# Second attention in 64 by 64 array tiles, with 512-wide exponentials

### Which function is being tuned?

```python
def _L2_conv_ref(x, Wf, bf, Wg, bg, Wh, bh, Wv, bv, gamma):   # C = 64
    xf = x.reshape(b, c, N)                                   # N = 96 * 96 = 9216
    f = einsum('kc,bcn->bkn', Wf, xf) + bf                    # queries, C // 8 rows
    g = einsum('kc,bcn->bkn', Wg, xf) + bg                    # keys
    h = einsum('kc,bcn->bkn', Wh, xf) + bh                    # values, C // 2 rows
    A = softmax(einsum('bki,bkj->bij', f, g), axis=-1)
    o = einsum('bcj,bij->bci', h, A)
    o = einsum('kc,bcn->bkn', Wv, o) + bv
    return gamma * o.reshape(b, c, H, W) + x
```

### What was edited?

In the second attention every score, maximum and value product is cut into tiles of 64 rows by 64 columns of the array. Scores are made one key tile of 128 at a time, into three banks (0, 1, 2), two tiles ahead; the exponentials are 128 x 512. Maxima of the opposite row half are placed behind each tile's scores. The values of a tile are four products of 256 columns: halves of the keys by halves of the queries, into banks 3 and 4, one for each half of the keys. ScalarE copies both halves of the sums out and GpSimd adds them. The query projection is made for the two row halves apart, and the output projection shares a bank with the spread reciprocals. The ring of maxima moves to banks 5, 6 and 7 and picks the bank that comes free first. The first attention keeps its schedule.

```diff
+RINGS = (4, 5, 7), (5, 6, 7)
+HOLDS = {"max": 3, "queries": 5, "row": 4, "den": 4, "spread": 6}
+SBANKS = (0, 1, 2)
+SUMS = (3, 4)
+TILES = NKT
+SAHEAD = 2
+TSLOTS = 2 * SLOTS
+TAKE_AT, ROUND_TILE = 1, 2
...
-            return ps[:, RING[ring[key][0]], :]
+            att = int(len(key) > 1 and key[1] >= LCH)
+            return ps[:, RINGS[att][ring[key][0]], :]
...
+        OB2 = ps[:, SUMS[0]:SUMS[1] + 1, 0:QC // 2]
+        tprobs = probs[:, :, :].rearrange("p a (t q) -> p (a t) q", t=HV)
+        osb_parts = dsum[:, :].rearrange("p (r q) -> p r q", r=HV)
...
+            def join_halves(cg):
+                pool.wait_ge(o_taken, cg + 1)
+                pool.wait_ge(proj_out, cg + 1)
+                pool.tensor_tensor(osb[:, 0:QC // 2], osb_parts[:, 0, :], osb_parts[:, 1, :], ALU.add).then_inc(o_joined, 1)
...
+                def exponentials_of_tile(g):
+                    act.wait_ge(tile_scores, 2 * (g + 1))
+                    act.activation(tprobs[:, g % TSLOTS, :], ps[:, SBANKS[g % len(SBANKS)], :], ACT.Exp).then_inc(tile_probs, 1)
+                def take_halves(cg):
+                    act.wait_ge(sums_done, 4 * (cg - LCH + 1))
+                    wait(act, o_joined, cg - LCH)
+                    act.activation(osb_parts, OB2, ACT.Copy).then_inc(o_taken, 1)
...
-                        exponentials(cg * PAIRS + p)
-                        if p == 1 and cg > LCH:
-                            take_o(cg - 1)
-                        if p == KEEP_AT[1] and cg > LCH:
+                    for i in range(TILES):
+                        exponentials_of_tile((cg - LCH) * TILES + i)
+                        if i == TAKE_AT and cg > LCH:
+                            take_halves(cg - 1)
+                        if i == ROUND_TILE and cg < 2 * LCH - 2:
+                            round_queries(cg + 2)
+                        if i == 2 * KEEP_AT[1] and cg > LCH:
                             keep_reciprocals(cg - 1)
-                        if p == BIAS_AT[1] and cg > LCH:
+                        if i == 2 * BIAS_AT[1] and cg > LCH:
                             add_bias(cg - 1)
-                        if p == SHIFT_AT[1] and cg < 2 * LCH - 1:
+                        if i == 2 * SHIFT_AT[1] + 1 and cg < 2 * LCH - 1:
                             shift(cg + 1)
-                        if p == ROUND_AT and cg < 2 * LCH - 2:
-                            round_queries(cg + 2)
-                take_o(2 * LCH - 1)
+                take_halves(2 * LCH - 1)
...
             def attend1():
-                def scores(cg, p):
-                    pe.wait_ge(probs_ready, cg * PAIRS + p + 1)
-                    for t in range(2):
-                        mm = pe.matmul(ps[:, 2 * (p % 2) + t, :], KH[side(t), at(p * KT, KT)], QA[side(t), cg % QBUF, :],
-                                       start=True, stop=True)
-                    mm.then_inc(scores_ready, 1)
+                def scores(g):
+                    cg, (p, t), bank = LCH + g // TILES, divmod(g % TILES, HV), SBANKS[g % len(SBANKS)]
+                    if g % TILES == 0:
+                        pe.wait_ge(shift_ready, cg + 1)
+                    wait(pe, tile_probs, g + 1 - len(SBANKS))
+                    for half in range(HV):
+                        pe.matmul(ps[side(half), bank, :], KH[side(t), at(p * KT + C * half, C)], QA[side(t), cg % QBUF, :],
+                                  start=True, stop=True).then_inc(tile_scores, 1)
+                def maxima_of(cg, p, e):
+                    for to, v in steps_at(cg, p):
+                        if v == 0:
+                            pe.wait_ge(q_ready, to + 1)
+                        kc, qt = divmod(v, QT)
+                        bank = claim("max", to, v, e)
+                        for half in range(HV):
+                            pe.matmul(bank[side(half), :], QA[side(e), to % QBUF, at(qt * P + C * half, C)], KH[side(e), at(kc * QC, QC)],
+                                      start=True, stop=True).then_inc(max_ready[ring["max", to, v, e][0]], 1)
+                def values_of(g):
+                    cg, i = LCH + g // TILES, g % TILES
+                    pe.wait_ge(tile_probs, g + 1)
+                    if i == 0:
+                        wait(pe, o_taken, cg)
+                    for half in range(HV):
+                        for r in range(HV):
+                            mm = pe.matmul(ps[side(half), SUMS[r], 0:QC // 2], VX[side(r), i, :],
+                                           tprobs[side(r), g % TSLOTS, at(half * QC // 2, QC // 2)], start=i == 0, stop=i == TILES - 1)
+                            if i == TILES - 1:
+                                mm.then_inc(sums_done, 1)
                 def denominators(cg):
-                    pe.wait_ge(o_taken, cg + 1)
+                    pe.wait_ge(o_joined, cg - LCH + 1)
                     bank = claim("den", cg)
                     for qt in range(QT):
                         for i in range(HV):
-                            mm = pe.matmul(bank[side(i), qt:qt + 1], osb[:, qt * P + C * i:qt * P + C * i + C], col("den"),
+                            mm = pe.matmul(bank[side(i), qt:qt + 1], osb[:, at(qt % HV * P + C * i, C)], col(f"den{qt // HV}"),
                                            start=True, stop=True)
                     mm.then_inc(d_ready, 1)
+                def project_out_and_spread(cg):
+                    pe.wait_ge(rcol_ready, cg + 1)
+                    bank = claim("spread", cg)
+                    for i in range(HV):
+                        mm = pe.matmul(bank[side(i), QC // 2:QC], wt(f"wv{i}"), osb[:, 0:QC // 2], start=True, stop=True)
+                    mm.then_inc(proj_out, 1)
+                    for qt in range(QT // 2):
+                        for i in range(HV):
+                            part = i * QT // 2 + qt
+                            mm = pe.matmul(bank[side(i), qt * P:(qt + 1) * P], rcol[:, part:part + 1].broadcast_to([P, C]), ident,
+                                           start=True, stop=True)
+                    mm.then_inc(rden_ps, 1)
                 def chunk(cg, first, last):
-                    for p in range(PAIRS):
-                        if p + 1 < PAIRS:
-                            scores(cg, p + 1)
-                        elif not last:
-                            pe.wait_ge(shift_ready, cg + 2)
-                            scores(cg + 1, 0)
-                        if p == QUERIES_AT and cg < 2 * LCH - 2:
+                    begin = (cg - LCH) * TILES
+                    for i in range(TILES):
+                        p, t = divmod(i, HV)
+                        if begin + i + SAHEAD < LCH * TILES:
+                            scores(begin + i + SAHEAD)
+                        maxima_of(cg, p, 1 - t)
+                        if i > 0 or not first:
+                            values_of(begin + i - 1)
+                        if i == 0 and cg < 2 * LCH - 2:
                             project_queries(1, cg + 2)
-                        maxima(cg, p)
-                        if p > 0 or not first:
-                            values(cg - (p == 0), (p - 1) % PAIRS)
-                        if not first:
+                        if t == 1 and not first:
                             if p == DENOMINATOR_AT[1]:
                                 denominators(cg - 1)
                             if p == SPREAD_AT[1]:
-                                spread_reciprocals(cg - 1)
-                            if p == OUT_AT[1]:
-                                project_out(cg - 1)
-                        if p == ROW_AT[1] and not last:
+                                project_out_and_spread(cg - 1)
+                        if t == 1 and p == ROW_AT[1] and not last:
                             max_row(cg + 1)
...
-            def take_max(cg, v):
+            def take_max(cg, v, e):
                 kc, qt = divmod(v, QT)
-                for e in range(HV):
-                    b, _, n = ring["max", cg, v, e]
-                    dve.wait_ge(max_ready[b], n)
-                    dve.tensor_reduce(mxp[:, cg % 2, qt, at(HV * kc + e, 1)], bank_of("max", cg, v, e), AX.X,
-                                      ALU.max).then_inc(max_taken[b], 1)
+                b, _, _, n = ring["max", cg, v, e]
+                dve.wait_ge(max_ready[b], n)
+                dve.tensor_reduce(mxp[:, cg % 2, qt, at(HV * kc + e, 1)], bank_of("max", cg, v, e), AX.X,
+                                  ALU.max).then_inc(max_taken[b], 1)
```

More of the change, by code:

```diff
@@ L55 @@
 FRESH = 2
-FOLD_AT, DENOMINATOR_AT, KEEP_AT, RECIPROCAL_AT, OUT_AT, FINISH_AT = 4, (7, 4), (11, 7), (7, 4), (13, 9), 17
-SPREAD_AT, BIAS_AT, MAXIMA_AT = (9, 6), (16, 12), 30
+FOLD_AT, DENOMINATOR_AT, KEEP_AT, RECIPROCAL_AT, OUT_AT, FINISH_AT = 4, (7, 4), (11, 8), (7, 5), (13, 9), 17
+SPREAD_AT, BIAS_AT, MAXIMA_AT = (9, 7), (16, 12), 30
 QUERIES_AT, ROUND_AT, ROW_AT, SHIFT_AT = 18, 19, (31, 30), (33, 31)
-RING = (4, 5, 7)
+RINGS = (4, 5, 7), (5, 6, 7)
```

(149 more changed lines are left out.)

### What does the profiler show before the change?

How to read it: one execution, slowest core, us unless ns; L and a number is a source line. 1 busy time by engine, 2 the same in 40 slices (tenths; PEclk the granted TensorE clock), 3 DMA queues, 4 the chain that set the end, 5 groups by cost and what they waited for, 6 DMA issues and landing times. The chain is left out here.

```text
span 2771.0 us, 41119 instructions; the slowest of 8 cores (2737.1 to 2771.0 us)
## 1 busy us (share of the span) xinstructions
PE 2615.3 (94%) x15395; PEld 813.3 (29%) x15395; DVE 2302.3 (83%) x3704; ACT 1522.3 (55%) x1719; POOL 1165.8 (42%) x793
## 2 busy tenths in 40 slices
PE   6999999999999999999996769999999999999997
PEld 2333333333333333333334422222222222222224
DVE  6899999999999989999978868888888888888842
ACT  4454544454445445444552245666666666666674
POOL 4577777777777777777874700000000000000000
PEclk7999999999999999999988969999999999999998
DMA  1000000000000000000000000000000000000000
GB/s 55 1 1 1 1 1 1 1 1 1 1 1 1 1 1 1 1 1 1 1 2 1 1 1 1 1 1 1 1 1 1 1 1 1 1 1 1 1 1 9
DMA packets 1527, 7.02 MB, mean 3 GB/s; under 512 B 304, under 2 KB 816, under 8 KB 1200
## 3 DMA queue, kind: packets, MB, share of 16 engines
q1 hardware_dynamic: 1040, 3.00, 0.4%
q10 hardware_dynamic: 288, 1.40, 0.2%
HBM read 3.76 MB, written 0.59 MB: 2 GB/s over the span
## 5 line engine op out<-in xcount | busy, mean ns | idle before, releaser
L705 ACT ACTIVATE probs<-ps 128x1024 f32<-128x1024 f32 x1296 | 1294.3, 1023 | 915.6 <-PE ps L1071 587.6
L1469 DVE TENSOR_REDUCE mxp<-ps 128x1 f32<-128x512 f32 x2448 | 1571.1, 684 | 271.8 <-PE ps L1020 263.5
L1030 PE MATMUL ps<-probs,arena 128*64 128x512 f32 x5184 | 1369.9, 629 | 4.5 <-ACT osb L686 4.5
L1020 PE MATMUL ps<-arena,QA 64*128 64x512 f16 x2448 | 516.2, 389 | 44.9 <-DVE QB L1360 18.8
L559 POOL TENSOR_TENSOR acc<-acc,probs 128x592 f32<-128x592 f32 (+1 forms) x288 | 428.0, 1486 | 269.6 <-ACT probs L705 268.0
L559 POOL TENSOR_TENSOR acc_odd<-acc_odd,probs 128x592 f32<-128x592 f32 (+1 forms) x288 | 503.9, 1750 | 6.1 <-ACT probs L705 5.4
L578 POOL TENSOR_TENSOR X<-X,tmp 64x512 f32<-64x512 f32 x34 | 47.5, 1397 | 1074.7 <-ACT tmp L725 1073.3
L1454 DVE TENSOR_TENSOR acc<-acc,probs 128x432 f32<-128x432 f32 (+1 forms) x612 | 467.9, 764 | 4.6 <-ACT probs L705 0.8
L1030 PEld LDWEIGHTS ps<-probs,arena 128*64 128x64 f32 x5184 | 292.5, 138 | 601.6 <-issue 516.7
L1071 PE MATMUL ps<-QA,arena 64*128 64x512 f16 x2592 | 425.8, 396 | 0.0
L1071 PE MATMUL ps<-QB,arena 64*128 64x512 f16 x1296 | 274.3, 396 | 0.0
(11 more groups left out here) (186 smaller groups left out, 1149.1 us busy)
## 6 DMA issues: line engine op xcount, KB each, us to landing
X<-image SPq DMA_DIRECT2D x3, 768.0 KB, 13.9
par<-params ACTq DMA_DIRECT2D x1, 1136.5 KB, 14.1
out_dram<-arena SPq DMA_DIRECT2D x4, 144.0 KB, 2.0
par<-params ACTq DMA_DIRECT2D x1, 235.0 KB, 7.3
arena<-X SPq DMA_DIRECT2D x2, 24.0 KB, 1.8
```

The costliest lines, as they stand in the source:

```text
L705: act.activation(probs[:, n % SLOTS, :], S[n % 2], ACT.Exp).then_inc(probs_ready, 1)
L1020: pe.matmul(bank, QA[side(e), to % QBUF, qt * P:(qt + 1) * P], KH[side(e), at(kc * QC, QC)], start=True, stop=True).then_inc(max_ready[rin ...
L1030: mm = pe.matmul(OB[side(t), :], VX[:, 2 * p + t, :], probs[:, (cg * PAIRS + p) % SLOTS, t * QC:(t + 1) * QC], start=p == 0, stop=p == PAI ...
L1469: dve.tensor_reduce(mxp[:, cg % 2, qt, at(HV * kc + e, 1)], bank_of("max", cg, v, e), AX.X, ALU.max).then_inc(max_taken[b], 1)
```

### How long did it take before?

| what | value |
|---|---|
| time, median of 3 runs | 2698.1 us |
| span of the profiled execution (slowest core, core 3) | 2771.0 us |
| PE busy, x instructions | 2615.3 us (94%), x15395 |
| DVE busy | 2302.3 us (83%) |
| ACT busy | 1522.3 us (55%) |
| POOL busy | 1165.8 us (42%) |
| exponentials, 128 x 1024, both attentions | x1296, 1023 ns each |
| maxima, 128 x 512, both attentions | x2448, 684 ns each |
| value products, both attentions | x5184 records, 629 ns each |

### Did it help?

Run time went down by 4.5%.

The kernel after takes 2,577.4 us against 2,698.1 us before: the ratio is 0.9554, with a 95% interval of 0.9535 to 0.9574, or 4.5% faster. The profiled execution spans 2,575.9 us.

What follows compares the result with a forecast made beforehand. TensorE was taken to bound the second attention. Of 0.27 us per pair beside the streaming, 0.17 us would go: 648 x 0.17 = 110 us less, giving 2,590 us, with a range of 2,545 to 2,720 us.

Steps and rivals of the forecast that it cites:

- The main cause: Second attention, beside a pair's values: array turns tile shape and back, 0.27 us; uniform tiles should lose most, at most 170 us.
- TensorE bounds the second attention: Second attention, about 1,080 us: TensorE bounds it, busy 98.01 us of 100, VectorE 81.28, ScalarE 67.42.
- Four 64 by 64 tiles stream at once: Second attention: uniform 64 by 64 tiles stream as many columns as before, four tiles at once.
- The sum: Per pair at 2.4 GHz: two groups of 512 columns, 0.21 us each, plus values 0.85 us, 1.28 us streaming.
- 24 weight loads per pair: Strongest way to slower: 24 loads are 1.2 us; a third exposed gives at least 1.68 us per pair, about 2,785 us.
- The part taken off for VectorE and ScalarE: Per pair: PE, VectorE and ScalarE within a few per cent, so a fall of 0.17 us instead of 0.27, 110 us.
- Two exponentials: ScalarE, per pair: two at the 0.597 us price of a 512-wide copy make 1.19 us instead of 1.02.

### Why was the prediction right, and where its parts were off?

**The main cause.** The kernel is faster because TensorE no longer changes its tile shape twice for each pair of key tiles. A pair fell from 1.547 to 1.295 us; by an estimate from the number of columns, 1.28 us is what streaming them alone takes at 2.4 GHz, the full granted clock that the stretch has in both kernels. With the scores and maxima alone put back to 64 by 128 the kernel took 2,902 us, and with the values alone put back to 128 by 64 it took 2,913 us, against 2,577 us: in both, two changes came back into each of the 1,296 key tiles, and each tile took 0.27 us more. One change costs 0.13 us on average. In the kernel before, some 0.10 us stood ahead of the values (0.31 us from the maxima's start to the values', less 0.21 us of streaming) and 0.16 us between the values' start and the next scores (1.01 us less 0.85 of streaming), together 0.26 of a pair's 1.55 us. The weight loads show what is lost: in uniform tiles the values' loads start 0.22 us before their products, and across a change of shape they start together with them, about 0.1 us after the streaming before has ended. The Trainium skill, page "TensorEngine Tiling (Array Packing)", section "Key Properties", states that "Changing tiling mode (not just tile) drains the TensorE"; the traces agree with it, with 0.13 us for each change.

**TensorE bounds the second attention: right.** It was busy 98 us of 100, and cutting each exponential of the kernel before in two, which put ScalarE from 67 to 72 us of 100, moved nothing (ratio 1.0001, interval 0.9990 to 1.0011). The narrower exponentials have no share in the gain by themselves. The schedule by single key tiles with its third score bank stayed in the two runs that put one shape back, and both were slower than the kernel before (2,902 and 2,913 us against 2,698 us); a run with that schedule and both shapes of before was not made.

**Four 64 by 64 tiles stream at once: right.** The sum needed 1.28 us for a pair if score tiles of one row half stream beside maxima tiles of the other, and value tiles fill all four places, and 1.295 us was measured.

**24 weight loads per pair: the strongest danger, and it did not come.** The prediction priced them at 1.2 us in a row and feared that a third of that would stick out, 0.40 us per pair. They keep the load path busy 69 us of 100, 1.0 us per pair, and none of it shows in the pair's time. The Trainium skill, page "TensorE: Matmul & The Clock Gate", section "The mechanism" of its part on packing, says that a weight load overlaps products in flight "only when row_grp differs", that is, when it goes to other rows of the array; the same section also lets a load into the background weight buffer run ahead of products in flight. This trace differs from the first and fits the second. Each row half has 1.28 us of streaming to do in the 1.295 us of a pair, so both have products in flight nearly all the time, and loads run for 1.0 us of each pair beside them. In one key tile of the trace after, scores start in one row half at 2050.10 us, maxima in the other at 2050.28 us and the first values at 2050.32 us, while eight value loads run from 2050.10 to 2050.63 us.

**The part taken off for VectorE and ScalarE: right in size, wrong in most of its cause.** The forecast took a net 0.17 us per pair instead of 0.27, or 110 us, because TensorE, VectorE and ScalarE would be nearly equally loaded. A chunk's period fell from 59.5 to 52.8 us, 0.18 us per pair, and the kernel gained 121 us: 0.252 x 648 = 163 us from the pairs, less 43 us for the small products and waits of the chunks, which grew from 3.8 to 6.2 us per chunk. So the size is right, but VectorE's load explains only a third of it: with VectorE's maxima over half the columns, which took it from 92 to 62 us of 100, a chunk got back 0.8 of these 2.4 us, 14 us in all, and TensorE's waits fell from 1.8 to 0.95 us per chunk, about the 1.0 us that they had been before the change. (The kernel took 2,558 us, 19 us less; the other 5 us came in the first chunk.) The remaining 1.6 us per chunk, 29 us, are TensorE's own time, which the forecast had no term for; that its allowance covered them was luck. A part of it is small products of 128 rows by 64 columns that now stand alone between 64 by 64 tiles and bring two changes of their own, where before they followed values of their own shape: about 0.24 us for one block and, with about three such blocks per chunk, an estimated 13 us. This is read from the chain of waits and was not tried alone, and the cause of the last 16 us or so stays open.

**ScalarE was priced too high.** Two exponentials were put at 1.19 us, from single copies of 0.597 us. Back to back they take 1.08 us from the start of the first to the end of the second, as neighbours overlap; one of 1,024 takes 1.02 us. So cutting them costs ScalarE 0.06 us per pair. It is not the limit after the change either: it is busy 80 us of 100, and TensorE's products wait for VectorE alone.

### What carries over to other kernels?

Where TensorE is the bound, look in the timeline for weight loads that start together with their products: that is where the tile shape changes, here 0.13 us each time, and giving all products of the inner loop one shape is worth it even if their number triples. By the chain of waits, though no run tried it, small products of another shape should stand next to each other, or beside something of their own shape. Before an engine is called the next limit because it is 92% busy, make its work shorter for a run: here that returned only a third of what each chunk had given back. And compare the waits with those of the kernel before: 1.0 us of the 1.8 us per chunk had been there already, for other reasons.

### What did the runs show of the hardware that was not expected?

- The price of a change of tile shape was, within 0.01 us, the same for 64 by 128 to 64 by 64 (0.27 us for two) and for 64 by 64 to 128 by 64 (0.27 us for two), and it is paid also where no product spans both row halves.
- 24 weight loads and 24 matmul records per 1.295 us of a pair were taken by TensorE with only 0.015 us above the estimated 1.28 us of pure streaming.
- Of two 128 x 512 exponentials back to back, the second starts 0.48 us after the first, though each lasts 0.60 us (two take 1.08 us).
